# An expert layer computed for every token, against one routed, sorted by expert and gathered back

## The chip, the cores and the metric

The kernel runs on one core of a Trainium2 chip. The metric is the device time of one execution in microseconds (us), from one launch that computes the whole two-layer block.

## The reference

Input x is 16 sequences of 256 tokens by 256 features, float32. The block is a chain of four residual parts, each on a layer norm of x:

```python
x = x + L0_attn(layernorm(x))      # 16 heads of 16, causal, RoPE
x = x + L0_ffn(layernorm(x))       # silu(gate) * up, 1024 wide, then down
x = x + L1_attn(layernorm(x))      # 16 query heads on 4 key/value heads
x = x + L1_ffn(layernorm(x))
# L1_ffn: scores = x @ Wg.T (8 experts), the two highest, softmax over these two
for e in range(8):
    h = silu(x @ W1[e].T) * (x @ W2[e].T)      # 176 wide
    y = y + w[..., e:e+1] * (h @ W3[e].T)      # w is zero but for two experts a token
```

So each token needs two of the eight experts; the reference computes all eight and weights six with zero.

## The kernel before, in words

All of x stays in SBUF as `x_res`. The program is four stages, one after another, with a barrier of all engines between them (`end_of_phase`): attention 0, feed-forward 0, attention 1 and feed-forward 1, the experts. Each stage's work is written out by hand as one queue for each engine; semaphores order them. TensorE multiplies float32r values: a float32 matrix is split into a rounded high part and the rest, and a product is three matmuls (high x high, high x low, low x high).

Attention 1 (`attention(1, ...)`, steps `pe_step1`, `act_step1`, `v_step1`, `p_step1`, `sp_step1`) works on one sequence a step, software-pipelined over several: at step t TensorE transposes queries and keys of t+2 (L271), does the main scores of t (L333, L336) and the scores for the maxima of t+1 (L285 to L298), projects t+3 (`pe_proj`, L242 to L260), transposes the divided output of t-1 (L386), does the values of t (L367), transposes the maxima (L311) and projects the output of t-1 (`pe_out`, L396, L242 to L244). VectorE ends a step with `v_oT` (L780), `v_m` (L756) and the residual add `v_res` (L786). Meanwhile SyncE loads the expert weights in 16 chunks into `wstage` and POOL splits them into `wff_hi` and `wff_lo` (`p_weights`, L891, L893). Steps in the middle are a hardware loop, the first and last ones written out.

Feed-forward 1 (`feed_forward(1, ...)`) treats the eight experts as one layer of 8 x 176 = 1408 hidden units, 11 chunks of 128, for blocks of 512 tokens: 8 blocks, 88 chunks. For each chunk TensorE does 12 matmuls of 512 columns for W1 and W2 (`pe_up`, L1253 to L1255), one that spreads the token's expert weights over the hidden units (`pe_w`, L1264) and, two chunks later, 12 of 256 columns down (`pe_down`, L1333 to L1336). ScalarE does silu and the high part, VectorE the two products (L1285, L1289) and the low part (L1293). The gate's scores (`pe_scores`, L1108 to L1110), the ranking (`v_rank`, `v_select`), the weights by tanh and their transpose (`pe_wT`) are done one block ahead inside the same stage.

```python
for m in range(NM):
    if blk_live(n):
        pe_up(pe, n, p, m)
        pe_w(pe, n, p, m)
    if m < LAG:
        pe_down(pe, n - 1, NM - LAG + m)
    else:
        pe_down(pe, n, m - LAG)
```

## Time and profile before

| | |
|---|---|
| median of 3 runs | 1480.09 us (1475.77 to 1483.6) |
| the profiled execution, its own time | 1471.26 us |
| its span, first to last instruction | 1469.5 us |
| mean granted TensorE clock | 0.901 of full |
| TensorE busy | 1375.5 us, 94% |
| VectorE, ScalarE, POOL busy | 51%, 36%, 20% |
| 8744 matmuls, 72.13 MB moved by DMA | |

The profile is one execution. Busy time of an engine is the sum of its instructions; a wait is the idle time ahead of an instruction, put down to the engine whose semaphore came last. A granted clock of 1.00 is 2.4 GHz, 0.50 is 1.2 GHz. A matmul's duration is modelled and overlaps the next one's, so the distance between two starts is the better price.

### The profile page before, as it was taken

What the parts mean: (1) busy time and instruction counts of PE and PEld (TensorE: products, weight loads), DVE (VectorE), ACT (ScalarE), POOL (GpSimd) and SP (SyncE); (2) the same over time, 40 slices, a digit from 0 to 9 for tenths busy, and PEclk for the clock granted to TensorE, in tenths of its full rate; (3) what the DMA queues carried; (4) which work ended last, traced back from release to release, by engine and by line L of the source; (5) the groups of instructions that cost most, each with busy time, mean ns of one, the idle gap of its engine ahead of it and who ended that gap; (6) DMA issues with size and microseconds to landing.
All of it is one profiled execution on the core that took longest, in us unless ns stands there. A gap on an engine that the chain in (4) does not pass through costs nothing.

```text
span 1469.5 us, 25054 instructions
## 1 busy us (share of the span) xinstructions
PE 1375.5 (94%) x8744; PEld 1070.1 (73%) x8744; DVE 750.2 (51%) x1574; ACT 525.8 (36%) x966; POOL 289.3 (20%) x425
## 2 busy tenths in 40 slices
PE   3989999999879999999879999988999999999998
PEld 2766667666657888888756777756777787777877
DVE  3566666766523544454333545425455555555543
ACT  2245555554434333333222434323233233232322
POOL 4244444444220000000032434310000000000000
PEclk8699999999868999999955868758999999999999
DMA  6344443443300000000021212200000000000000
GB/s 209 111 125 133 120 130 111 129 133 113 89 2 17 1 1 1 0 0 0 1 77 51 77 50 76 76 11 0 1 15 15 1 15 15 0 14 0 16 15 15
DMA packets 58786, 72.13 MB, mean 49 GB/s; under 512 B 11414, under 2 KB 50140, under 8 KB 58716
## 3 DMA queue, kind: packets, MB, share of 16 engines
q1 hardware_dynamic: 58716, 71.20, 16.2%
q8 instruction: 44, 0.72, 0.2%
q14 instruction: 26, 0.21, 0.0%
HBM read 45.46 MB, written 25.17 MB: 48 GB/s over the span
## 4 chain that ended last, share of the span: by engine, by line
PE 46%; DVE 2%; issue 1%; ACT 1%; POOL 0%; DVEq 0%; POOLq 0%
PE bank L1253 6%; PE bank L1254 6%; PE bank L1255 6%; PE bank L1333 4%; PE bank L1336 3%; PE bank L1335 3%; PE bank L1264 2%; PE bank L298 2%; PE bank L333 2%; PE bank L242 2%; PE bank L336 1%; PE bank L244 1%; PE bank L243 1%; PE bank L250 1%; PE bank L367 1%; PE bank L260 1%
## 5 line engine op out<-in xcount | busy, mean ns | idle before, releaser
L1253 PE MATMUL bank<-f_xF_hi,wff_hi 128*128 128x512 f32 x608 | 248.7, 409 | 1.4 <-DVE f_xF_lo L1152 1.4
L1254 PE MATMUL bank<-f_xF_lo,wff_hi 128*128 128x512 f32 x608 | 244.6, 402 | 0.0
L1255 PE MATMUL bank<-f_xF_hi,wff_lo 128*128 128x512 f32 x608 | 243.1, 400 | 0.0
L1285 DVE TENSOR_TENSOR f_hf<-bank,f_sg 128x512 f32<-128x512 f32 x152 | 105.0, 691 | 228.8 <-PE bank L1255 195.3
L750 DVE TENSOR_REDUCE a_negm<-bank 128x2 f32<-128x512 f32 (+1 forms) x240 | 162.8, 686 | 101.7 <-PE bank L298 101.5
L603 ACT ACTIVATE a_prob<-bank 128x512 f32<-128x512 f32 x240 | 141.9, 597 | 166.6 <-PE bank L333 138.0
L1277 ACT CAST f_h_hi<-f_hf 128x512 fp32r<-128x512 f32 x152 | 94.3, 620 | 291.4 <-DVE f_hf L1289 194.4
L1333 PE MATMUL bank<-wff_hi,f_h_hi 128*128 128x256 f32 x608 | 180.8, 297 | 0.3 <-DVE x_res L1385 0.3
L1336 PE MATMUL bank<-wff_hi,f_h_lo 128*128 128x256 f32 x608 | 171.6, 282 | 0.0
L1335 PE MATMUL bank<-wff_lo,f_h_hi 128*128 128x256 f32 x608 | 170.9, 281 | 0.0
L1293 DVE TENSOR_TENSOR f_h_lo<-f_hf,f_h_hi 128x512 fp32r<-128x512 f32 x152 | 105.4, 693 | 105.4 <-ACT f_h_hi L1277 105.4
L333 PE MATMUL bank<-a_Q,a_K 50*128 50x256 f32 (+3 forms) x640 | 155.1, 327 | 1.4 <-DMA a_Q<-a_msplit 0.8
L1271 ACT ACTIVATE f_sg<-bank 128x512 f32<-128x512 f32 x152 | 90.6, 596 | 172.8 <-PE bank L1255 172.4
L298 PE MATMUL bank<-a_K,a_Q 48*128 48x256 f32 (+1 forms) x640 | 148.4, 336 | 0.0
L333 PEld LDWEIGHTS bank<-a_Q,a_K 50*128 50x128 f32 (+1 forms) x640 | 107.2, 207 | 46.0 <-issue 31.5
L1255 PEld LDWEIGHTS bank<-f_xF_hi,wff_lo 128*128 128x128 f32 x608 | 116.4, 191 | 28.3
L1253 PEld LDWEIGHTS bank<-f_xF_hi,wff_hi 128*128 128x128 f32 x608 | 117.2, 193 | 24.5 <-DVE f_xF_lo L1152 1.8
L1333 PEld LDWEIGHTS bank<-wff_hi,f_h_hi 128*128 128x128 f32 x608 | 114.6, 188 | 24.6 <-issue 21.9
L1254 PEld LDWEIGHTS bank<-f_xF_lo,wff_hi 128*128 128x128 f32 x608 | 116.9, 192 | 21.1
L881 POOL TENSOR_SCALAR_AFFINE_SELECT a_prob<-a_prob 128x1024 f32<-128x1024 f32 x80 | 87.6, 1094 | 212.0 <-ACT a_prob L603 212.0
L1335 PEld LDWEIGHTS bank<-wff_lo,f_h_hi 128*128 128x128 f32 x608 | 115.2, 189 | 2.5
L298 PEld LDWEIGHTS bank<-a_K,a_Q 48*128 48x128 f32 x640 | 100.7, 209 | 18.5 <-issue 17.6
(136 smaller groups left out, 2255.9 us busy)
## 6 DMA issues: line engine op xcount, KB each, us to landing
scr<-a_split SPq DMA_DIRECT2D x64, 256.0 KB, 2.5
a_Q<-scr SPq DMA_DIRECT2D x240, 64.0 KB, 2.4
a_K<-scr SPq DMA_DIRECT2D x240, 64.0 KB, 2.5
wstage<-w_moe SPq DMA_DIRECT2D x16, 264.0 KB, 2.8
scr<-a_split SPq DMA_DIRECT2D x32, 128.0 KB, 1.8
out<-x_res SPq DMA_DIRECT2D x16, 256.0 KB, 2.2
x_res<-x_in SPq DMA_DIRECT2D x1, 3584.0 KB, 14.9
wstage<-w_ff SPq DMA_DIRECT2D x16, 192.0 KB, 2.5
```

Source lines behind the costliest of these rows:

```text
L298: mm = pe.matmul(o[:, i, :], R.Q[b:b + 48, p, sl, queries], R.K[b:b + 48, p, sl, keys], start=False, stop=True, skip_group_check=True)
L333: mm = pe.matmul(o, R.K[b:b + A.DEPTH, p, sl, keys], R.Q[b:b + A.DEPTH, p, sl, queries], start=True, stop=(L == 0))
L603: nc.scalar.activation(o, src, ACT.Exp, scale=float(HD) ** -0.5).then_inc(S.exps, 1)
L750: nc.vector.tensor_reduce(R.negm[:, p, j, c0:c0 + n], ps[bank][:, :].rearrange("p (h k) -> p h k", h=n), axis=AX.X, op=ALU.max, negate=Tru ...
L1253: pe.matmul(o[:, :], wh, xh, start=(c == 0), stop=False)
L1254: pe.matmul(o[:, :], wh, xl, start=False, stop=False)
L1255: mm = pe.matmul(o[:, :], wl, xh, start=False, stop=(c == NC - 1))
L1285: nc.vector.tensor_tensor(h, banks(p, m)[1][:, :], R.sg[:, turn(p, m), :], ALU.mult).then_inc(S.h_f32, 1)
L1293: nc.vector.tensor_tensor(R.h_lo[:, m % 4, :], R.hf[:, turn(p, m), :], R.h_hi[:, m % 4, :].bitcast(F32), ALU.subtract).then_inc(S.h_lo, 1)
L1333: pe.matmul(o, hi, w_down(wff_hi, m), start=(m == 0 and j % 2 == 0), stop=False, skip_group_check=True)
L1335: pe.matmul(o, hi, w_down(wff_lo, m), start=False, stop=False, skip_group_check=True)
L1336: mm = pe.matmul(o, lo, w_down(wff_hi, m), start=False, stop=(m == NM - 1 and j % 2 == 1), skip_group_check=True)
```

## The change: what it does

The last stage is replaced. Instead of all experts for all tokens:

1. **Routing, inside attention 1.** Two steps after a sequence's residual add, its layer norm, transposes, gate scores and ranks are computed (`routing`: `v_ln`, `p_ln`, `act_xn`, `pe_xT`, `act_hi`, `v_lo`, `pe_scores`, `v_rank`). Two matmuls on the 0/1 matrix `chosen` count, for each token and expert, how many tokens before it chose that expert (`pe_pos`); with running totals carried from sequence to sequence VectorE gets the row of each of a token's two copies (`v_index`), and POOL scatters the normed rows to DRAM (`x_sorted`, 4 indirect DMAs of 128 rows for each sequence). Each expert has its own region there. Attention 1 now ends 4 steps behind instead of 1.
2. **Table.** At the start of the last stage VectorE works out which expert and which rows each tile of 128 rows has (`v_table`). Sequences form two groups, of 10 and 6, with 47 and 31 tiles: 78 in all, whatever the data. Regions end with rows of zeros (`p_fill`, 8 indirect DMAs a group); tiles left over read spare rows that SyncE zeroed in feed-forward 0.
3. **78 tiles of one expert each** (`experts`). SyncE reads a tile's row from the table into a register and loads its 128 rows; TensorE reads two offsets into registers and takes the weights at these. Up is 6 matmuls with the tokens stationary and 352 weight columns moving, hidden units are transposed, down is 5 matmuls of 256 columns; the tile is written to `y_sorted`.
4. **Gathers.** When a group's tiles are stored, POOL gathers each token's two results, 64 indirect DMAs in all, and VectorE adds them to x with the token's weights. SyncE stores x at the end.

The order of the work on one tile, by engine: TensorE `up(i)`, two register loads, `hT(i-1)`, `down(i-2)`, `xT(i+2)`; ScalarE `silu(i)`, `hT(i-1)`, `y(i-2)`, `xT(i+2)`; VectorE `h(i)`, `hT(i-1)`, `xT(i+2)`.

The diff, cut to its core:

```diff
@@ pe_step1 @@
+                    if live(t - 4):
+                        pe.wait_ge(route.S.chain, (t - 4) * route.LINKS + 11)
                     pe_oN(pe, t - 1, 6, [0, 1])
...
+                    route.pe_xT(pe, t - 3, q, 7)
                 if live(t + 3):
                     pe_proj(pe, t + 3, q, 5, 0, E, S.qk_ps)
...
+                    route.pe_scores(pe, t - 3)
                 if live(t - 1):
+                    if live(t - 3):
+                        pe.wait_ge(route.S.chain, (t - 3) * route.LINKS + 1)
                     pe_oT(pe, t - 1, 6)
...
                     pe_out(pe, t - 1, 6)
+                if live(t - 3):
+                    if live(t - 1):
+                        pe.wait_ge(S.residual, t)
+                    route.pe_pos(pe, t - 3)
@@ v_step1 @@
+                if live(t - 2):
+                    route.v_ln(dve, t - 2)
...
+                if live(t - 4):
+                    route.v_weights(dve, t - 4)
+                if live(t - 3):
+                    route.v_rank(dve, t - 3)
                 if live(t - 1):
                     v_oT(dve, t - 1, 6)
                 if live(t + 1):
                     v_m(dve, t + 1, 7)
                 if live(t - 1):
                     v_res(dve, t - 1, 6)
+                if live(t - 3):
+                    route.v_index(dve, t - 3, q)
@@ p_step1 @@
+                if live(t - 3):
+                    route.p_scatter(pool, t - 3, 1 - p)
+                for g, (_, b) in enumerate(GROUPS):
+                    if isinstance(t, int) and t - 3 == b - 1:
+                        route.p_fill(pool, g)
@@ routing @@
+            def pe_pos(pe, s):
+                pe.wait_ge(S.chain, s * LINKS + 7)
+                chosen = R.chosen[:, :, :].rearrange("p j e -> p (j e)")
+                pe.matmul(ps[6][:, NS:2 * NS], maskb[:, 0, :], chosen, start=True, stop=True)
+                pe.matmul(ps[6][:, 2 * NS:3 * NS], R.oneb, chosen, start=True, stop=True)\
+                    .then_inc(S.pos_ps, 1)
@@ experts, TensorE @@
+                def offsets(i):
+                    return (eng.value_load(R.table[0:1, 0, i:i + 1], min_val=0, max_val=(NEXP - 1) * UP1),
+                            eng.value_load(R.table[0:1, 1, i:i + 1], min_val=0, max_val=(NEXP - 1) * E))
...
+                for i in range(NTILES + 2):
+                    if i < NTILES:
+                        up(i, at[i][0])
+                    if i + 1 < NTILES:
...
+                        at[i + 1] = offsets(i + 1)
+                    if 1 <= i <= NTILES:
+                        hT(i - 1)
+                    if i >= 2:
+                        down(i - 2, at[i - 2][1])
+                    if i + 2 < NTILES:
+                        xT(i + 2)
@@ experts, POOL @@
+                    for k in range(3):
+                        eng.wait_ge(S.stored[k], 16 * uses(last, k, 3))
+                    for n in range(first, end_item[g]):
...
+                        nc.gpsimd.indirect_dma_start(
+                            out=R.ring[:, n % 8, :], out_offset=None, in_=y_sorted[g],
+                            in_offset=bass.IndirectOffsetOnAxis(ap=R.index[:, w:w + 1].bitcast(U32), axis=0))\
+                            .then_inc(S.gathered[s % 2], 16)
```

TensorE's queue in the last stage, a chunk before (`f_xF` the tokens, `f_h` the hidden units, L1264 the spreading of weights):

```order
L1255 MATMUL bank<-f_xF_hi,wff_lo 128x512
L1264 MATMUL bank<-f_wT,f_sel 128x512 [waits f1_h_f32]
L1333 MATMUL bank<-wff_hi,f_h_hi 128x256 [waits f1_h_lo]
L1335 MATMUL bank<-wff_lo,f_h_hi 128x256
L1336 MATMUL bank<-wff_hi,f_h_lo 128x256
```

And from the end of a tile's up to the next tile's transposes in the change (`m_Q` holds the table, `m_xT` the tokens, `m_h` the hidden units, `m_xs` the rows loaded):

```order
L594 MATMUL bank<-wff_lo,m_xT_hi 128x352
L595 MATMUL bank<-wff_hi,m_xT_lo 128x352
L582 TENSOR_LOAD m_Q
L582 ISA x2
L583 TENSOR_LOAD m_Q
L583 ISA x2
L603 MATMUL bank<-ident,m_h 128x128 [waits e_hT_lo,e_h]
L603 MATMUL bank<-ident,m_h 128x128
L614 ISA [waits e_y,e_hT_lo]
L614 MATMUL bank<-wff_hi,m_hT_hi 128x256
```

What moved: matmuls of 512 columns that followed each other became groups of 352 and 256 with two loads into registers between them.

TensorE's queue at the end of a step of attention 1 before, the output projection (L396, L242 to L244) and the next step's first transpose (L271):

```order
L396 MATMUL bank<-bias_rows,ones_rows 128x256
L242 MATMUL bank<-wat_hi,a_oT_hi 128x256
L243 MATMUL bank<-wat_lo,a_oT_hi 128x256
L244 MATMUL bank<-wat_hi,a_oT_lo 128x256
L271 MATMUL bank<-ident,a_rot 128x128 [waits a1_rotated,a1_maxT_lo]
```

The same place in the change:

```order
L963 MATMUL bank<-bias_rows,ones_rows 128x256
L809 MATMUL bank<-wat_hi,a_oT_hi 128x256
L810 MATMUL bank<-wat_lo,a_oT_hi 128x256
L811 MATMUL bank<-wat_hi,a_oT_lo 128x256
L360 REGISTER_ALU [waits a1_residual]
L362 MATMUL bank<-m_K,maskb 128x16 [waits r_chain]
L363 MATMUL bank<-m_K 128x16
L838 MATMUL bank<-ident,a_rot 128x128 [waits a1_rotated,a1_maxT_lo]
```

What moved: between the projection and the next step stand two matmuls that wait for the residual add.

## Rows read from the trace of the kernel before

**Rows 1.** Busy time by stretch: attention 1 and the experts; columns named in the first line.

```profile
core 0: us, PE busy (x) PEld busy (x) DVE busy (x) ACT busy (x) POOL busy (x), PEclk, DMA share, GB/s
...
735.00:987.00 252.00, 235.26 (x1217) 170.47 (x1216) 107.75 (x303) 81.19 (x188) 81.63 (x126) 0.64 0.20 59
987.00:1469.00 482.00, 471.51 (x2488) 373.55 (x2488) 249.38 (x499) 139.04 (x241) 19.16 (x42) 0.97 0.03 10
```

**Rows 2.** Timeline of TensorE in the expert stage: start us, duration us, what.

```profile
1043.26 0.39 PE L1254 MATMUL bank<-f_xF_lo,wff_hi 128*128 128x512 f32 x1
1043.49 0.40 PE L1255 MATMUL bank<-f_xF_hi,wff_lo 128*128 128x512 f32 x1
1043.82 0.50 PE L1264 MATMUL bank<-f_wT,f_sel 64*128 64x512 f32 x1
```

**Rows 3.** Timeline of VectorE in attention 1: five of its 16 residual adds.

```profile
792.71 0.69 DVE L786 TENSOR_TENSOR x_res<-bank,x_res 128x512 f32<-128x512 f32 x1 [1.20 <-PE bank L244]
810.90 0.69 DVE L786 TENSOR_TENSOR x_res<-bank,x_res 128x512 f32 x1 [1.24 <-PE bank L244]
...
837.62 0.69 DVE L786 TENSOR_TENSOR x_res<-bank,x_res 128x512 f32 x1 [0.84 <-PE bank L244]
848.45 0.69 DVE L786 TENSOR_TENSOR x_res<-bank,x_res 128x512 f32 x1 [0.86 <-PE bank L244]
...
986.38 0.69 DVE L786 TENSOR_TENSOR x_res<-bank,x_res 128x512 f32<-128x512 f32 x1 [2.17 <-PE bank L244]
```

**Rows 4.** Busy time by stretch, columns as in rows 1: three stretches of attention 1.

```profile
740.00:760.00 20.00, 15.24 (x52) 11.23 (x53) 6.87 (x20) 5.12 (x13) 7.67 (x14) 0.50 0.31 93
793.00:811.00 18.00, 18.00 (x79) 13.01 (x77) 6.64 (x20) 5.18 (x12) 5.15 (x8) 0.50 0.18 53
838.00:849.00 11.00, 10.61 (x80) 7.84 (x80) 6.90 (x20) 5.32 (x13) 5.29 (x9) 1.00 0.28 84
```

**Rows 5.** Timeline of TensorE: four transposes and their successor, at each clock.

```profile
867.74 1.11 PE L250 MATMUL bank<-ident,a_rot 128*128 128x128 f32 x4
868.78 0.47 PE L333 MATMUL bank<-a_Q,a_K 48*128 48x128 f32 x1
...
882.62 0.65 PE L250 MATMUL bank<-ident,a_rot 128*128 128x128 f32 x4
883.21 0.32 PE L333 MATMUL bank<-a_Q,a_K 48*128 48x128 f32 x1
```

**Rows 6.** Timeline of TensorE: the last of 24 score matmuls, and what follows.

```profile
1033.98 0.25 PE L1110 MATMUL bank<-wg_hi,f_xF_lo 128*128 128x8 f32 x1
1034.09 0.25 PE L1108 MATMUL bank<-wg_hi,f_xF_hi 128*128 128x8 f32 x1
...
1034.62 0.78 PE L1253 MATMUL bank<-f_xF_hi,wff_hi 128*128 128x512 f32 x1
1035.19 0.63 PE L1254 MATMUL bank<-f_xF_lo,wff_hi 128*128 128x512 f32 x1
1035.62 0.63 PE L1255 MATMUL bank<-f_xF_hi,wff_lo 128*128 128x512 f32 x1
```

**Rows 7.** Timeline of VectorE: dependent operations of the ranking.

```profile
1001.48 0.42 DVE L1183 TENSOR_REDUCE f_rank<-f_gt 128x32 f32<-128x256 f32 x1
1001.93 0.18 DVE L1186 TENSOR_SCALAR f_halfsel<-f_rank 128x32 f32<-128x32 f32 x1
1002.15 0.19 DVE L1191 TENSOR_TENSOR f_tz<-f_halfsel,f_sc 128x32 f32<-128x32 f32 x1
```

**Rows 8.** Source-line rows: duration ns min/median/max, first and last start; then the DMA's KB and landing us.

```profile
L1398 SPq DMA_DIRECT2D out<-x_res x16: 378/380/426, 1072.2 to 1466.7; - x16
...
L786 DVEq FUSED_REGOPS  x20: 64/64/99, 111.5 to 935.7; - x20
...
out<-x_res SPq DMA_DIRECT2D x16, 256.0 KB, 2.2
```

**Rows 9.** Groups by line: busy us and mean ns of one, on 256 columns.

```profile
L619 ACT CAST a_oT_hi<-bank 64x256 fp32r<-64x256 f32 x16 | 5.8, 365 | 29.6 <-PE bank L386 29.6
L737 DVE TENSOR_TENSOR a_split<-bank,a_split 128x256 fp32r<-128x256 f32 x16 | 6.8, 425 | 8.1 <-ACT a_split L580 7.7
```

More of the change, by code:

```diff
@@ L56, with __init__, token_groups @@
 WB_CHUNK = (2 * INTER0 * NC + INTER0 // P * E) // NSEQ
-WD_CHUNK = (2 * INTER1 * NC + INTER1 // P * E) // NSEQ
-WMAX = WD_CHUNK * NSEQ
+UP1 = NC * 2 * HID
+REST = HID - P
+WD_MAIN = NEXP * (UP1 + E)
+WD_TAIL = NEXP * E
+WD_CHUNK = (WD_MAIN + WD_TAIL) // NSEQ
+WM_CHUNK, WT_CHUNK = WD_MAIN // NSEQ, WD_TAIL // NSEQ
+WMAX = max(WB_CHUNK * NSEQ, WD_MAIN)
+GROUPS = ((0, 10), (10, NSEQ))
+class Group:
+    def __init__(self, row, tile, seqs):
+        self.row, self.tile, self.seqs = row, tile, seqs
+        tokens = (seqs[1] - seqs[0]) * T
+        self.cap = tokens + P
+        self.tiles = (2 * tokens - NEXP) // P + NEXP
+        self.rows = NEXP * self.cap + self.tiles * P
+def token_groups():
+    out, row, tile = [], 0, 0
+    for seqs in GROUPS:
+        out.append(Group(row, tile, seqs))
+        row, tile = row + out[-1].rows, tile + out[-1].tiles
+    return out
+TOKENS = token_groups()
+NTILES = sum(g.tiles for g in TOKENS)
+SORTED = sum(g.rows for g in TOKENS)
+MOST = max(g.tiles for g in TOKENS)
 def cols(start, size):
@@ L194, in attention @@
+        def attention(L, region, route=None):
             A = Attn(L)
@@ L1004, in attention @@
                         sp=sp_step0 if L == 0 else sp_step1, ln=S, ln_tiles=NSEQ * NT, ln_smalls=NSEQ * 4,
-                        v_ln=v_ln, p_ln=p_ln, ahead=3 if L == 0 else 4, behind=2 if L == 0 else 1)
+                        residual=S.residual, v_ln=v_ln, p_ln=p_ln, ahead=3 if L == 0 else 4, behind=2 if L == 0 else 4, first=2 if L == 0 else 6)
         def first_ln(eng, engine, old, new):
@@ L1019, in run_attention @@
             step, ahead, behind = layer[engine], layer["ahead"], layer["behind"]
-            first = behind + behind % 2
+            first = layer["first"]
             end = (NSEQ - ahead) // 2 * 2
@@ L1392, in sp_step @@
             def sp_step(sp, n, p):
-                if moe and blk_live(n - 1):
-                    dst = out.rearrange("b (j p) e -> p (b j) e", p=P)
-                    for r in range(2):
-                        sp.wait_ge(S.residual, (n - 1) * 2 + r + 1)
-                        tiles = cols(BT * (n - 1) + 2 * r, 2)
-                        sp.dma_start(dst[:, tiles, :], x[:, tiles, :]).then_inc(S.stored, 16)
+                return
             def prep_first(engine, eng):
@@ new lines, in build @@
+        RM.hT_lo = rm("hT_lo", [P, 2, E], F32R)
+        RM.y = rm("y", [P, 3, E])
+        rm("pad", [P, (24 * 1024 - 18816) // 4])
+        RM.Q = rm("Q", [P, 2, 8, T])
+        RM.K = rm("K", [P, 2, 8, T])
+        keep = RM.Q[:, 0, 6:8, :].rearrange("p h t -> p (h t)")
+        RM.table = keep[:, 0:3 * NTILES].rearrange("p (v i) -> p v i", v=3).bitcast(I32)
+        at = 3 * NTILES
+        RM.rows = keep[:, at:at + 4 * NSEQ]
+        RM.index = RM.rows.bitcast(I32)
+        RM.weights = keep[:, at + 4 * NSEQ:at + 8 * NSEQ]
@@ new lines, in build @@
+        RM.ring = RM.K[:, 0, :, :]
+        scratch = RM.Q[:, 1, 6:8, :].rearrange("p h t -> p (h t)")
+        RM.load, RM.each, RM.until = (scratch[:, 8 * k:8 * k + 8] for k in range(3))
+        RM.expert = scratch[:, 24:24 + MOST]
+        RM.shift = scratch[:, 128:128 + 4 * NSEQ]
+        RM.local = scratch[:, 24 + MOST:24 + 2 * MOST]
+        RM.big = RM.Q[:, 1, 4:6, :].rearrange("p h t -> p (h t)")
+        RR = Names()
+        RR.xn = [RM.Q[:, p, 4:6, :] for p in range(2)]
+        RR.xT_hi, RR.xT_lo = (RA.K[:, p, 4:6, :].rearrange("p h t -> p (h t)") for p in range(2))
@@ new lines, in build @@
+        small = RM.K[:, 1, 6:8, :].rearrange("p h t -> p (h t)")
+        RR.st = small[:, 0:12].rearrange("p (j n) -> p j n", j=NT)
+        RR.mv = small[:, 12:16].rearrange("p (j n) -> p j n", j=NT)
+        RR.rs = small[:, 16:20].rearrange("p (j n) -> p j n", j=2)
+        RR.nmr = small[:, 20:22]
+        RR.apart, RR.th = small[:, 22:24], small[:, 24:26]
+        RR.both = small[:, 32:64].rearrange("p (m j e) -> p m j e", m=2, j=NT)
+        RR.rank = small[:, 64:80].rearrange("p (j e) -> p j e", j=NT)
@@ L1508, in build @@
+        RR.oneb = small[:, 184:248].bitcast(BF16)
+        RR.lower = small[:, 248:249]
+        RR.zeros = RA.split[:, 1, 1, 0:E].bitcast(F32)
+        RR.fill, RR.lane = RM.fill, RM.lane
+        RR.rows, RR.weights, RR.ends, RR.base, RR.carry = RM.rows, RM.weights, RM.ends, RM.base, RM.carry
         A0 = attention(0, RA)
         F0 = feed_forward(0, RF)
-        A1 = attention(1, RA)
-        F1 = feed_forward(1, RF)
+        route = routing(RR)
+        A1 = attention(1, RA, route)
+        RR.residual = A1["residual"]
@@ L1514, in build @@
+        X1 = experts(RM, route)
         raw0 = RA.v[:, :, :, :, :].rearrange("p a j h d -> p (a j h d)")
```

794 lines of the change are left out of this document (587 added, 207 removed).

## The prediction

> **What bounds it now.** I read the stretches first, one row per stage, for busy time and granted clock. The last stage, the experts computed for every token, is 482 us of the 1469.5 us span, TensorE busy 98% of it at nearly full clock [rows 1]. The matmul rows say how it is filled: 512-column matmuls start 0.23 us apart without a pause, and a matmul with a wait ahead of it costs 0.1 us more [rows 2]. So this stage is TensorE streaming, 88 chunks of 12 matmuls of 512 columns, 12 of 256 and one selector. The second attention layer is the other stage touched. Its rate is read from the residual adds, one a step: 18.2 us a step while the clock is 0.50, 10.8 us while it is 1.00 [rows 3, 4]. In both states TensorE is busy 96 to 100% of the step and VectorE 6.6 to 6.9 us of it, so TensorE's queue sets the step and the clock sets its length. The reader is to see that the clock here is 0.64 on average, against 0.97 in the last stage.
>
> **Streaming saved.** Now 78 tiles of 128 rows: per tile 6 matmuls of 352 columns, 5 of 256 and 4 transposes. That is 3,400 columns a tile where a chunk has 9,700 (482/88 = 5.5 us a chunk), 78 x 3,400 against 88 x 9,700: only a third of the streaming has to stay. What the tile costs beside it decides.
> At full clock: 352 columns are 352/512 of 0.233 = 0.16 us, six make 0.96; five of 256 make 0.58; four transposes 0.59 [rows 5], split in two groups, so 0.1 more; heads of the up and down groups 0.2; the four register instructions after the loads 0.26 at 0.064 each [rows 8]. Sum 2.7 us.
> At half clock: 512 columns start 0.43 apart [rows 6], so six of 352 make 1.77, five of 256 make 1.07, transposes 1.04 [rows 5] and 0.2, heads 0.4, registers 0.26. Sum 4.74 us.
>
> **The two register loads.** Between the up matmuls of a tile and its next transposes TensorE's queue now holds two loads of an offset from SBUF, and hT, down and the next transposes are queued behind them. The trace has no such load. From below, a register instruction takes 0.064 us; from above, a transfer lands 2.2 us after its issue [rows 8]. I take 0.38 us each, the nearest row: SyncE's DMA issue, also one sequencer instruction that reaches outside its queue. The first load starts while the last up matmul still runs, which gives back one matmul: 0.16 or 0.3 us. A tile is then 2.7+0.76-0.16 = 3.3 us at full clock and 4.74+0.76-0.3 = 5.2 us at half.
> The Trainium skill, DMA: Bandwidth & Descriptors, Latency and other measured facts, puts the floor of a tensor_load near 600 ns; with that a tile would be 0.44 us longer and the whole 34 us. No row here shows it.
>
> **Other engines of a tile.** ScalarE copies 3 times 256 columns (0.37 us) and does one silu: 1.4 us. VectorE subtracts twice 256 columns (0.42) and multiplies 176 and 48: 1.4 us [rows 9]. SyncE issues two transfers, 0.76 us, and one load. All lie beside TensorE's 3.3 us or more; loads are four tiles ahead, landing 2.2 us. If TensorE got down to 2 us a tile, ScalarE and SyncE would be next.
>
> **Head and tail of the stage.** The table of tiles is 20 linked VectorE operations before anything else can start: 15 small at 0.22 us and 5 on 376 elements at about 0.55 (0.45 for 256) [rows 7] = 6 us; then load, transfer, transposes, split: 5 us. The second table comes at tile 4, 28 links, 9 us, of which about 5 are not covered by the tile's slack. After the last tile: 4 us to drain it, 2.6 to store it, then 24 gathers by POOL, one after another, since they need every store; last landing, adds and output 6 us. A gather's price is not in the trace: from below SyncE's issue, 0.38 us, from above 2.2 us if each had to land; I take 1.0 us, between them, since POOL makes up 128 addresses: 24 us. The other 40 gathers lie beside 31 tiles. Sum beside the tiles: 11+5+4+2.6+24+6 = 53 us. The stage is 53+78 x 5.2 = 459 us at half clock, 53+78 x 3.3 = 310 us at full, against 482 [rows 1].
>
> **Routing in the second attention layer.** Per step TensorE gets 4 transposes (0.6 at full, 1.05 at half clock), 12 score matmuls at 0.11 us [rows 6], doubled at half (1.3, 2.6), and two position matmuls (0.5, 0.65). The second order piece shows that the position matmuls, the last of the step, wait for the residual add: about 0.4 us until the last matmul has ended (its duration, [rows 2]) and 0.69 us of add [rows 3], in which TensorE stands idle and the next step is queued behind. Before, that add lay beside the next step. With the heads: +3.9 us at full, +5.8 us at half clock. VectorE gets 6.1 us: statistics 1.25, low part 0.7, rank 2.0, index 1.85, weights 0.3; 6.9+6.1 = 13 us, under TensorE's 15 or 24, but the rank chain now stands ahead of the subtraction that the output projection waits for, 0.7 us more at full clock. ScalarE and POOL stay below the step: POOL 5.3+1.5+1+4 scatters.
> In the 15 steps between the first and last add (193.7 us [rows 3]) this is 15 x 5.8 = 87 us at half clock. At the present mix (28% of the 252 us at full clock, 6.6 steps) it is 8.4 x 5.8+6.6 x 4.6 = 79 us. If the full-clock steps are lost, 6.6 x 7.36 = 48 us more: 135 us.
> Three steps are added at the end. Two carry only routing, one dependent chain through all engines, about 10 us each; then 12 scatters and fills by POOL before the barrier, at 1.0 us: 34 us in all. The fills of the first ten sequences, the 10 MB of spare rows written during the first feed-forward (DMA idle there) and the extra 128 weight columns a step are covered.
>
> **Which clock.** The clock was 1.00 in the dense stage and fell to half right after 24 matmuls of 8 columns [rows 2, 6]. In the attention layer it stays at half from 741 us past 811 us although TensorE is busy up to 100%, at narrower matmuls [rows 4]. Per step the new attention streams the same columns in a longer time, and a tile streams 3,900 columns in 3.3 us at full clock, half of the time, where the dense stage streams nearly all of it. So I take half clock for both stages.
> The Trainium skill, TensorE: Matmul & The Clock Gate, Why this matters for your kernels, warns of matmuls with M<512 whose bursts are broken by waits: the clock then keeps falling back. The tile's 352 and 256 columns with loads between are such. By that rule the sum is the 1617 us below; by the full clock of the dense rows it would be the 1408 us of the first rival.
>
> **Sum.** 1471.3 us, the profiled execution's own time, +135+34-23 = 1617 us. The median of the runs shown is 0.6% above that execution; I forecast **1620 us**. This case's own range, with loads of 0.1 to 0.8 us, is 1560 to 1690.
>
> **Rivals.**
> - Clock kept (other side: faster). The tile runs at full clock and attention keeps its mix: 79+30-172 = -63, 1408 us. For it: dense K=128 matmuls are what held 1.00 in the last stage. Against: the idle loads. It decides from a tile under about 3.8 us, with attention's +109: 53+78p < 373. Chance 0.22.
> - Experts at full clock, attention at half: 169-172 = -3, 1468 us, no change. Chance 0.13.
> - Attention keeps its mix, experts at half: 109-23 = +86, 1557 us. Chance 0.10.
> - Loads become the bound, at 1.3 us each: a tile 7.0 us, stage 599, +117+169: 1757 us. For it: they stand alone in the queue. Against: nothing in the trace, only the near row. At the 2.2 us of a landing it would be 1897. Chance 0.15.
> - The change can't fail to do what it says: tile counts are fixed at 78 and the routing runs in any case.
> The forecast has 0.40.
>
> **Numbers.** The range 1420 to 1740 us leaves out the lower part of the first rival and the upper of the load rival. This kernel's runs can't tell less than 0.5% from no change. Faster takes the first rival and half of the second (0.28), same 0.04, slower the rest (0.68). Since both signs are held, the likeliest case's own range stands above.
>
> **What would show it.** In the changed profile: granted clock near 0.5 in both stages; tiles 5.2 us apart, with two loads of 0.4 us between up and hT; attention adds 22 to 24 us apart, with a gap ahead of the position matmuls; POOL the releaser of the last 30 us. A tile at 3.3 us or a clock near 1 in the expert stage proves me wrong.

## The result and the profile after

The changed kernel takes 1431.84 us (median of 10 runs, 1425.34 to 1435.89) where the kernel before takes 1482.73 us beside it (10 runs, 1474.56 to 1488.74): ratio 0.9656, 95% interval 0.9631 to 0.9682, 3.4% faster. The forecast was 1620 us and slower, so its sign is wrong. The profiled execution has a span of 1425.7 us, 43.8 us less than before.

Busy time by stretch of the changed kernel: two of attention 1, its tail with the barrier, two of the tiles, the gathers.

```profile
core 0: us, PE busy (x) PEld busy (x) DVE busy (x) ACT busy (x) POOL busy (x), PEclk, DMA share, GB/s
735.00:831.00 96.00, 88.94 (x370) 64.87 (x370) 40.73 (x114) 29.19 (x66) 36.47 (x71) 0.50 0.20 58
831.00:1140.00 309.00, 258.16 (x1128) 192.96 (x1127) 155.78 (x559) 78.69 (x184) 151.47 (x231) 0.51 0.20 62
1140.00:1183.00 43.00, 14.15 (x73) 11.56 (x73) 14.69 (x51) 7.88 (x20) 8.41 (x9) 0.62 0.21 68
1183.00:1207.00 24.00, 18.91 (x100) 15.42 (x100) 14.74 (x56) 9.09 (x27) 0.00 (x0) 0.86 0.24 77
1207.00:1384.00 177.00, 173.67 (x993) 134.61 (x994) 97.92 (x303) 94.73 (x265) 37.90 (x40) 1.00 0.41 125
1384.00:1425.70 41.70, 1.66 (x9) 1.01 (x7) 10.46 (x25) 0.80 (x3) 23.36 (x24) 0.55 0.59 186
```

Read the clock column first. Attention 1 is at 0.50 and 0.51, with hardly a full-clock stretch where before there were some [rows 1, 4]. The tiles are at 1.00 for 177 us, TensorE 98% busy. The one was forecast, the other was not.

Timeline of VectorE in attention 1: the first residual add, two in the middle, the last of the 16 (first number: start us).

```profile
787.00 0.69 DVE L1379 TENSOR_TENSOR x_res<-bank,x_res 128x512 f32<-128x512 f32 x1 [1.20 <-PE bank L811]
...
900.09 0.69 DVE L1379 TENSOR_TENSOR x_res<-bank,x_res 128x512 f32 x1 [1.55 <-PE bank L811]
924.20 0.69 DVE L1379 TENSOR_TENSOR x_res<-bank,x_res 128x512 f32 x1 [1.56 <-PE bank L811]
...
1114.94 0.69 DVE L1379 TENSOR_TENSOR x_res<-bank,x_res 128x512 f32<-128x512 f32 x1 [2.16 <-PE bank L811]
```

The adds are 24.1 us apart and 15 steps take 327.9 us, where 193.7 us were read before [rows 3]: +134. TensorE's row of the position matmul shows the wait that stands where the two pieces of order put it:

```profile
900.91 0.19 PE L362 MATMUL bank<-m_K,maskb 128*128 128x16 bf16 x1 [0.97 <-DVE x_res L1379]
```

Timeline of TensorE, one tile, between its transposes of the rows (L578) and those of the next tile (lines in between left out):

```profile
1289.87 0.44 PE L578 MATMUL bank<-ident,m_xs 128*128 128x128 f32 x2
...
1290.95 0.32 PE L595 MATMUL bank<-wff_hi,m_xT_lo 128*128 x1
1291.28 0.41 PE L603 MATMUL bank<-ident,m_h 128*128 128x128 f32 x2
...
1292.50 0.44 PE L578 MATMUL bank<-ident,m_xs 128*128 128x128 f32 x2
```

This tile is 2.63 us; most are 2.6 to 2.8, 2.68 on average. The six up matmuls start 0.16 us apart, and from the last of them to the transposes of h, where the two loads stand in the queue, it is 0.33 us. The loads themselves, by source line on TensorE's sequencer (duration ns min/median/max):

```profile
L582 PEldq TENSOR_LOAD <-m_Q x78: 296/302/548, 1164.3 to 1378.4; - x78
L582 PEldq FUSED_REGOPS  x78: 151/151/167, 1164.8 to 1378.8; - x78
L582 PEldq SEQ_ASSERT  x78: 18/18/28, 1165.1 to 1379.0; - x78
```

So a load is 0.30 us and what follows it 0.17, twice a tile; with the gaps between them a load comes every 0.6 us. Of that the array sees only a part. In the tile above the sequencer, which hands TensorE's instructions to the array, starts the first load at 1289.9 us, when the transposes of the rows are only beginning, and ends the second one's register work at 1291.1, beside the six up matmuls (the first and the last of these instructions):

```profile
L582 PEldq TENSOR_LOAD <-m_Q x1: 308/308/308, 1289.9 to 1289.9; - x1
L583 PEldq SEQ_ASSERT  x1: 18/18/18, 1291.1 to 1291.1; - x1
```

POOL's last fill ahead of the barrier, VectorE's first instruction behind it, and POOL's first and last gather behind the last tile:

```profile
1149.89 0.96 POOL L434 DMA_INDIRECT x_sorted<-a_split,m_Q  x1 [0.30 <-issue]
1388.69 0.94 POOL L748 DMA_INDIRECT m_K<-y_sorted,m_Q  x1 [24.93 <-DMA y_sorted<-m_y]
...
1418.11 0.95 POOL L748 DMA_INDIRECT m_K<-y_sorted,m_Q  x1 [0.30 <-DVE x_res L709]
```

```profile
1157.57 0.55 DVE L713 MEMSET m_h<- 128x256 f32 x2 [21.83 <-POOLq L225]
```

L225 is the drain at the barrier: 6.7 us from the end of the last fill. The balance: attention 1 with its tail ends at 1157.6 instead of 987.2, +170; from there to the end it is 268 us instead of 482, -214; together -44, the difference of the spans.

### The profile page after: what moved, and what is told of

Same layout as the page of the kernel before. It is cut to its first block and busy times, and to the rows that moved or that the text cites. A ratio compares the mean times of both kernels' runs of the same rounds, so it can differ in the third digit from the quotient of the medians.

```text
span 1425.7 us, 25383 instructions
## 1 busy us (share of the span) xinstructions
PE 1216.4 (85%) x7714; PEld 939.6 (66%) x7714; DVE 731.9 (51%) x1893; ACT 526.8 (37%) x1102; POOL 446.9 (31%) x633
## 5 line engine op out<-in xcount | busy, mean ns | idle before, releaser
L1484 POOL TENSOR_SCALAR_AFFINE_SELECT a_prob<-a_prob 128x1024 f32<-128x1024 f32 x80 | 87.6, 1095 | 176.4 <-ACT a_prob L1190 176.3
L865 PEld LDWEIGHTS bank<-a_K,a_Q 48*128 48x128 f32 x640 | 103.6, 215 | 20.6 <-issue 20.2
L1776 PE MATMUL bank<-f_xF_hi,wff_hi 128*128 128x512 f32 x256 | 103.5, 404 | 1.4 <-DVE f_xF_lo L1739 1.4
L1777 PE MATMUL bank<-f_xF_lo,wff_hi 128*128 128x512 f32 x256 | 102.0, 398 | 0.0
L1778 PE MATMUL bank<-f_xF_hi,wff_lo 128*128 128x512 f32 x256 | 102.0, 398 | 0.0
L809 PE MATMUL bank<-wat_hi,a_xT_hi 128*128 128x256 f32 x256 | 95.4, 373 | 5.7 <-DVE wat_lo L2190 3.8
L426 POOL DMA_INDIRECT x_sorted<-m_Q,m_K x64 | 63.7, 995 | 102.6 <-DVE m_K L405 88.0
L934 PE MATMUL bank<-a_prob,a_v 128*32 128x128 f32 (+1 forms) x1280 | 81.0, 378 | 9.7 <-POOL a_prob L1484 9.3
L810 PE MATMUL bank<-wat_lo,a_xT_hi 128*128 128x256 f32 x256 | 85.0, 332 | 0.0
L811 PE MATMUL bank<-wat_hi,a_xT_lo 128*128 128x256 f32 x256 | 84.7, 331 | 0.0
L1833 PE MATMUL bank<-wff_hi,f_h_hi 128*128 128x256 f32 x256 | 71.6, 280 | 0.4 <-DVE x_res L1873 0.4
L1835 PE MATMUL bank<-wff_lo,f_h_hi 128*128 128x256 f32 x256 | 71.5, 279 | 0.0
```

What stands on the lines that cost most here:

```text
L809: pe.matmul(out_, lhs[0], rhs[0], start=start, stop=False)
L810: pe.matmul(out_, lhs[0], rhs[1], start=False, stop=False)
L811: return pe.matmul(out_, lhs[1], rhs[0], start=False, stop=stop)
L865: mm = pe.matmul(o[:, i, :], R.Q[b:b + 48, p, sl, queries], R.K[b:b + 48, p, sl, keys], start=False, stop=True, skip_group_check=True)
L934: mm = pe.matmul(o, R.v[:, p, kt, h, :], rhs, start=(kt == 0), stop=(kt == 1), skip_group_check=True)
L1484: nc.gpsimd.affine_select(out=v, in_=v, compare_op=ALU.is_ge, fill=0.0, base=0, pattern=[[0, 8], [1, P]], channel_multiplier=-1)\
```

## The experiments

Spans and step rows are of each run's profiled execution. Each ratio is to the kernel before as measured beside that run, so ratios compare better than medians. For attention 1 the time of 15 steps (first to last residual add) is the measure that the rest of the kernel doesn't blur.

| run | median us | ratio to before, interval | attention 1, 15 steps, us |
|---|---|---|---|
| before | 1482.73 | | 193.7 |
| the change | 1431.84 | 0.966 (0.963 to 0.968) | 327.9 |
| e1_fixed | 1409.77 | 0.952 (0.946 to 0.958) | |
| e2_loads6 | 1629.57 | 1.100 (1.093 to 1.107) | |
| e3_loads10 | 1832.93 | 1.238 (1.231 to 1.246) | |
| e4_narrow | 1468.22 | 0.991 (0.986 to 0.995) | |
| e5_pos | 1412.11 | 0.954 (0.946 to 0.961) | 312.7 |
| e6_score4 | 1422.64 | 0.959 (0.952 to 0.966) | 320.6 |
| e7_light | 1395.81 | 0.940 (0.933 to 0.947) | 296.2 |
| e8_split12 | 1431.27 | 0.963 (0.954 to 0.972) | |
| e9_spread | 1410.39 | 0.944 (0.928 to 0.960) | 301.9 |
| e10_light_spread | 1394.44 | 0.939 (0.930 to 0.948) | 287.5 |
| e11_tail | 1403.19 | 0.946 (0.937 to 0.955) | |
| e12_both | 1381.95 | 0.934 (0.924 to 0.944) | 305.7 |
| e13_wait | 1529.74 | 1.035 (1.031 to 1.040) | 252.2 |
| e14_work | 1557.12 | 1.055 (1.049 to 1.060) | 278.3 |
| e15_both | 1575.47 | 1.066 (1.061 to 1.071) | 286.4 |

### The two register loads and the clock of a tile

```diff
 def offsets(i):                                  # e1_fixed
-    return (eng.value_load(...), eng.value_load(...))
+    return 0, 0
```

> Leaves out the choice of the expert on TensorE: every tile is multiplied with the weights of expert 0, at constant offsets, so the two register loads a tile are gone; nothing else changes. Theory (the loads run in TensorE's sequencer beside the six up matmuls, the array is kept full): only the pause of about 0.3 us a tile ahead of the first down step can go, tile 2.63 to 2.3-2.6 us, at most 78 x 0.3 = 23 us, 1408 to 1430 us. Rival (the loads are exposed at 0.38 us each, as the prediction had it, and the clock hides it): tile 2.63 - 0.76 = 1.9 us, 57 us less, 1375 us. Second rival (fixed offsets change nothing, the 0.3 us is a matmul head): 1430 us.

```profile
1291.07 0.44 PE L578 MATMUL bank<-ident,m_xs 128*128 128x128 f32 x2
...
1292.15 0.32 PE L594 MATMUL bank<-wff_hi,m_xT_lo 128*128 128x352 f32 x1
1292.31 0.38 PE L602 MATMUL bank<-ident,m_h 128*128 128x128 f32 x2
```

Measured 1409.8 us. The transposes of h now start 0.16 us after the last up matmul instead of 0.33, and the tile is 2.33 us instead of 2.63: two loads cost 0.3 us a tile, 78 times 23 us, and the run is 22 us shorter. The theory holds: of the 1.2 us that the two sequences last, the matmuls already queued hide all but 0.3.

```diff
 def offsets(i):                                  # e2_loads6: 2 times, e3_loads10: 4 times
+    for _ in range(2):
+        eng.value_load(R.table[0:1, 0, i:i + 1], ...)
+        eng.value_load(R.table[0:1, 1, i:i + 1], ...)
     return (eng.value_load(...), eng.value_load(...))
```

> Six register loads a tile on TensorE instead of two (four extra whose values nobody uses), in front of the two real ones. By the trace a load and its two register instructions take about 0.6 us of the sequencer, so four more are 2.4 us; two take 1.2 us of a tile of 2.63 us. Theory (hidden up to the sequencer's slack, and the clock holds only while the array is busy nearly all the time): the array stands idle 1.5 to 2.4 us a tile, and if the clock stays full the tile is 4.2 to 5.0 us, +120 to +185 us, 1555 to 1615 us; if the clock falls to half, 2.4 us of idle beside 4.4 us of matmuls, 6 us a tile, about 1690 us. Rival (loads cost nothing on TensorE, they overlap fully): 1430 us.

> Ten register loads a tile on TensorE (eight extra, unused). Eight more are 4.8 us of sequencer. Theory (serial sequencer, clock lost with an idle array): tile 2.3 + 5.5 = 7.8 us at full clock, or 4.2 + 5.5 = 9.7 us at half clock, so 1830 or 1980 us; the granted clock of the stage tells which, and with the run of six loads it shows at what busy share the clock falls. Rival (loads overlap with each other or with matmuls): under 1600 us.

Two transposes of tiles 5.2 us apart in e2_loads6, the last two up matmuls, and the pause ahead of h:

```profile
1292.32 0.69 PE L578 MATMUL bank<-ident,m_xs 128*128 128x128 f32 x2
...
1293.98 0.49 PE L597 MATMUL bank<-wff_lo,m_xT_hi 128*128 x1
1294.27 0.49 PE L598 MATMUL bank<-wff_hi,m_xT_lo 128*128 x1
1295.55 0.66 PE L606 MATMUL bank<-ident,m_h 128*128 128x128 f32 x2 [0.78 <-issue]
...
1297.50 0.69 PE L578 MATMUL bank<-ident,m_xs 128*128 128x128 f32 x2
```

The same pause in e3_loads10:

```profile
1296.42 0.66 PE L606 MATMUL bank<-ident,m_h 128*128 128x128 f32 x2 [3.80 <-issue]
```

And the stretch 1250 to 1350 us of the tiles, e2_loads6 and e3_loads10 (columns as above):

```profile
1250.00:1350.00 100.00, 69.98 (x282) 55.28 (x280) 24.64 (x76) 26.64 (x75) 0.00 (x0) 0.71 0.16 51
```

```profile
1250.00:1350.00 100.00, 55.49 (x193) 44.47 (x191) 16.96 (x52) 18.55 (x52) 0.00 (x0) 0.59 0.11 35
```

Measured 1629.6 and 1832.9 us. From six loads to ten the whole run grows by 203 us, 78 x 4 loads: 0.65 us of the sequencer for each with its register work, once nothing hides it. The mean clock falls too: 1.00 with two loads, 0.71 with six, 0.59 with ten, with the array now idle in every tile. These are mixtures of the two levels: in e2_loads6 stretches of 10 us have between 0.50 and 0.83, and tiles lie 4.5 to 6.2 us apart. The tile shown runs at half clock (0.29 us between up matmuls instead of 0.16).

The theory holds in kind, that idle time costs clock, but its sizes don't fit as well. e2_loads6 lies between the 1555 to 1615 us forecast for full clock and the 1690 for half, as its clock does. e3_loads10 meets the 1830 us forecast for full clock although its clock was mostly half, so the 1980 us for half clock counted as added what overlaps in part. "They overlap fully" falls. The 5.2 us tile of the prediction is what four loads more make of it.

```diff
-eng.matmul(o, hi, wh, ...)                       # e4_narrow: 352 columns, 6 a tile
+for k in range(2):
+    u = o[:, k * HID:(k + 1) * HID]              # 176 columns, 12 a tile
+    ...
+    eng.matmul(u, hi, w[:, bass.ds(at + c * G2 + k * HID, HID)], ...)
```

> Each up matmul of 352 columns is split in two of 176: twelve a tile instead of six, the same columns and the same result. Theory (what holds the full clock is that the array is busy, not the width of a matmul): clock stays 1.00; six more matmuls at most 0.03 us each, tile 2.65 to 2.8 us, 1432 to 1446 us. Rival (narrow matmuls are what the attention layer is throttled for): the clock falls to half, tile 4.4 us or more, 1570 us or more.

```profile
1250.00:1350.00 100.00, 94.22 (x670) 79.90 (x668) 42.48 (x131) 45.37 (x127) 9.53 (x10) 1.00 0.31 95
```

Measured 1468.2 us, a tile of 3.1 us, clock 1.00. So matmuls of 176 columns hold the clock, and the rival falls. They also stream the columns of the tile of the change in a longer time, as the prediction had it for its tile, and that did not lower the clock. The price was under-sized: a matmul of 176 columns follows the one before at 0.11 us where half of 0.16 would be 0.08, 12 x 0.11 = 1.32 against 0.96, and the loads, with more instructions for the sequencer, show 0.1 us more.

### What sets a step of attention 1

e5_pos moves the position matmuls (and index, scatters) to the front of the next step; e9_spread puts the rest of the ranking and the position matmuls beside the next step's projection.

```diff
 # e5_pos, pe_step1
     pe_qkT(pe, t + 2, 0, 7)
+    if live(t - 4):
+        if live(t - 2): pe.wait_ge(S.residual, t - 1)
+        route.pe_pos(pe, t - 4)
...
     pe_out(pe, t - 1, 6)
-    if live(t - 3):
-        if live(t - 1): pe.wait_ge(S.residual, t)
-        route.pe_pos(pe, t - 3)
```

> The two position matmuls (and with them the index work of VectorE and the scatters) move from the end of a step of attention 1 to the front of the next, so that they no longer wait for the residual add of their own step. Theory (attention 1 is TensorE work at half clock plus this wait): the wait of 0.8 to 1.0 us a step goes, adds 23 us apart instead of 24, 14 x 0.9 = 13 us, 1412 to 1422 us, clock still half. Rival (the gap is what costs attention 1 its full clock): full-clock stretches return as before the change, adds 19 to 20 us apart on average, 1350 to 1385 us. Second rival (the wait only moves, to the transposes of the divided output behind VectorE's index work): 1430 us.

> Same work, another order in attention 1: VectorE copies the scores and goes straight on to the low part that the output projection waits for; the rest of the ranking, the position matmuls and the index work come in the next step, beside the projection, where VectorE stood idle for 4 us; ScalarE's normalised rows for routing and the scatters move with it. Theory (besides TensorE's own work, a chain through VectorE of some 3.2 us of ranking between the scores and the output projection sets the step, which is why the two runs with less TensorE work gained so little): the waits of TensorE ahead of L953, L963 and the position matmuls, 1.8 us a step, go; 22 us a step instead of 24, about 27 us off, 1400 to 1408 us, clock half. Rival (only the wait for the residual add mattered): as in the run e5_pos, 1412 us. Second rival (the scatters and ScalarE's rows come too late and hold the queue): 1425 us or more.

```profile
868.02 0.69 DVE L1379 TENSOR_TENSOR x_res<-bank,x_res 128x512 f32<-128x512 f32 x1 [1.72 <-PE bank L811]
891.57 0.69 DVE L1379 TENSOR_TENSOR x_res<-bank,x_res 128x512 f32 x1 [1.55 <-PE bank L811]
```

Those are two adds of e5_pos, 23.55 us apart; 15 steps are 15 us shorter and the run 20 us, 1412.1, inside the forecast. But only half of it is the wait that the theory spoke of: the first eleven steps gain 7.6 us, 0.7 each, and another 7.4 us come from the twelfth alone, 25.3 us in the change and 17.9 here. In that step of the change TensorE waits 7.2 us for POOL, which masks the probabilities (L1484) only behind four scatters and the eight fills of the first group, the last at 1062.5 us:

```profile
1062.54 0.96 POOL L434 DMA_INDIRECT x_sorted<-a_split,m_Q  x1 [0.30 <-issue]
...
1065.29 1.10 POOL L1484 TENSOR_SCALAR_AFFINE_SELECT a_prob<-a_prob 128x1024 f32<-128x1024 f32 x1
```

```profile
1066.44 1.51 PE L934 MATMUL bank<-a_prob,a_v 128*32 128x256 f32 x16 [7.16 <-POOL a_prob L1484]
```

Below, e8_split12 gives the first group two sequences more, and there the long step is the fourteenth, 24.9 us, with a wait of 10.0 us for the same line; its twelfth takes 18.1. e5_pos has the fills a step later and no such wait. The clock of its middle steps stays at half.

In e9_spread a step is 21.4 or 22.8 us in turn, and in every second one there is a short stretch at the higher clock, which the change has nowhere between 850 and 950 us:

```profile
866.00:870.00 4.00, 3.75 (x25) 3.26 (x25) 2.33 (x13) 0.47 (x2) 0.00 (x0) 0.84 0.00 0
910.00:914.00 4.00, 3.94 (x25) 3.36 (x25) 2.23 (x12) 0.47 (x2) 0.00 (x0) 0.79 0.00 0
```

15 steps take 26 us less than in the change and 11 us less than in e5_pos, 0.7 us each. How much of this is the ranking chain and how much those stretches isn't separated, and the median, 1410.4 us (1391.6 to 1417.6), can't be told from that of e5_pos. So the cost of the ranking chain is not shown.

```diff
 # e6_score4, pe_scores (e7_light: only c == 0, one transpose in pe_xT instead of 4,
 # and the order of e5_pos; e10_light_spread: the same work in the order of e9_spread)
-    pe.matmul(o, hi, gh, start=(c == 0), stop=False)
-    pe.matmul(o, hi, gl, start=False, stop=False)
-    mm = pe.matmul(o, lo, gh, start=False, stop=(c == NC - 1))
+    mm = pe.matmul(o, hi, gh, start=(c == 0), stop=(c == NC - 1))
```

> Leaves out the low parts in the gate's scores: 4 score matmuls a step of attention 1 instead of 12. Theory (the steps are TensorE work at half clock, a score matmul of 8 columns costs 0.21 us there): 8 x 0.21 = 1.7 us a step off, 15 steps, 26 us, 1400 to 1410 us, clock still half. Rival (the run of narrow score matmuls is what keeps the clock down): stretches at full clock return, 1340 to 1375 us. Second rival (VectorE's rank chain sets the step, not TensorE): under 5 us off, 1427 us or more.

> Takes nearly all of routing's work from TensorE in attention 1: 1 transpose a step instead of 4, 2 score matmuls instead of 12, and the position matmuls at the front of the next step as in the run of that name; leaves out the rest of the scores, so tokens go to other experts, in tiles of the same number. Theory (of the 134 us the steps grew by, some 85 are routing's work at half clock, some 50 the full-clock stretches lost): work off is 0.8 + 2.1 + 0.9 us at half clock, 3.8 us a step, 57 us, and if the full-clock stretches return another 50: 1375 us with the clock still half all through, about 1325 us if the mix of before returns. Rival (the clock is free of what routing does, as VectorE now sets the step): steps above 22 us, 1400 us or more.

> The order of e9_spread and the lighter routing of e7_light (1 transpose and 2 score matmuls a step on TensorE, the rest left out). Theory (with the ranking out of the way TensorE's queue sets the step again, so work taken from it counts in full): 0.8 + 2.1 us a step less than e9_spread, 19 us a step, 44 us off, 1355 to 1365 us, less if the full-clock stretches of before return. Rival (something else of VectorE sets the step): no shorter steps than e7_light, 22.4 us, 1390 to 1396 us.

Here my theory of attention 1 failed twice. e6_score4 takes 1.7 us of matmuls from a step and gains 0.5; e7_light takes 3.8 and gains 2.1. In the change TensorE waits 1.7 us a step in this part (12.1 us in seven steps). The waits of TensorE between 831 and 1000 us (us in total, times, longest) show where it goes, the change first, then e6_score4, e7_light and e10_light_spread:

```profile
PE bank L362 <- DVE x_res L1379: 6.4, 7, 1.0
PE bank L953 <- DVE m_K L338: 3.5, 7, 0.6
PE bank L963 <- DVE a_oT_lo L1373: 2.2, 7, 0.4
```

```profile
PE bank L951 <- DVE m_K L336: 9.4, 7, 1.7
PE bank L360 <- DVE x_res L1377: 7.2, 8, 1.0
PE bank L961 <- DVE a_oT_lo L1371: 5.7, 7, 1.2
```

```profile
PE bank L952 <- DVE m_K L337: 12.6, 7, 1.9
PE bank L962 <- DVE a_oT_lo L1372: 6.5, 7, 1.2
```

```profile
PE bank L956 <- DVE m_K L337: 14.2, 8, 2.5
```

L953, L951, L952 and L956 are the transposes of the divided output, which need the bank that VectorE still has to copy the scores from; VectorE comes to that copy only behind its last maximum and the rotation. So beside TensorE's queue stands a chain through VectorE nearly as long: work taken from the one is given back as a wait for the other. e10_light_spread frees the end of it (no wait ahead of the projection is left) and reaches 20.9 us a step, not the 19 expected, with 1.8 us of the wait ahead of L956. Its whole run, 1394.4 us, is no shorter than that of e7_light, 1395.8, as its rival had said: the 15 steps are 8.7 us shorter, but they start 5 us later in this execution, and from the last add to the barrier it is 46.3 us instead of 42.3. In all three the granted clock from 831 to 1000 us is 0.51 to 0.53.

### Where the full-clock stretches of attention 1 went

These three are the kernel before with a pause, narrow matmuls, or both added. The wait that e14_work shows is the one with which `pe_oT` begins anyway, put ahead of the new matmuls.

```diff
 # e13_wait, end of pe_step1
     pe_out(pe, t - 1, 6)
+    pe.wait_ge(S.residual, t)
+    plain(pe)                                    # one semaphore increment
 # e14_work, ahead of pe_oT (e15_both has both)
+    pe.wait_ge(S.divided, t * 2)
+    for _ in range(12):
+        pe.matmul(ps[6][:, 0:8], wat_hi[:, 0:P], wat_hi[:, 0:8], start=True, stop=True)
```

> The kernel before, with one more wait and no more work: at the end of a step of attention 1 TensorE waits for the residual add of its own step, as it does in the changed kernel. Theory (a pause of about 1 us a step is enough to lose the full-clock stretches of the second attention layer): all steps at half clock, 19 us apart, 15 x 1 us and 50 us of lost clock, 60 us over before, ratio 1.04. Rival (the stretches at full clock stay, the pause costs itself): 10 to 15 us over before, ratio 1.01.

> The kernel before, with 12 narrow matmuls more a step of attention 1 (8 columns each, their result is overwritten and used by nobody) and no further wait. Theory of the pause (only idle time loses the clock): the stretches at full clock stay, 12 x 0.11 to 0.21 us a step, 20 to 35 us over before, ratio 1.02. Rival (narrow matmuls lose it): all steps at half clock, 20.7 us apart, 85 us over before, ratio 1.06.

> The kernel before, with the wait of e13_wait and the 12 narrow matmuls of e14_work. If either loses the full clock, all steps are 21.7 us apart, 100 us over before, ratio 1.07. If it takes both, this is the only one of the three that does; if neither, the steps keep their mix and it is 35 to 50 us over before, ratio 1.03.

The stretch 835 to 935 us of the kernel before, of e13_wait and of e14_work:

```profile
835.00:935.00 100.00, 97.65 (x561) 71.16 (x554) 49.05 (x139) 36.90 (x88) 36.82 (x58) 0.73 0.22 65
```

```profile
835.00:935.00 100.00, 92.92 (x409) 67.19 (x408) 36.77 (x102) 28.10 (x65) 28.30 (x45) 0.53 0.18 54
```

```profile
835.00:935.00 100.00, 100.00 (x435) 75.41 (x433) 32.57 (x89) 24.60 (x58) 25.78 (x40) 0.50 0.15 45
```

Either loses all or most of it. The pause alone makes the 15 steps 58 us longer. TensorE's waits for the residual add sum to 18.9 us there and to 0.8 before, so some 18 us are the pause itself and 40 the clock. The narrow matmuls alone make each step 20.6 us and the 15 steps 85 us longer: 12 x 0.21 = 2.5 us a step or 38 us are their own, the other 47 us are the clock, with TensorE shown 100% busy. Both together give 93, not 58 + 85: the clock is lost once. The theory that only idle time loses it falls with e14_work. Whether it is the narrowness or any added work was not tried: there is no run with 12 wide matmuls in their place. For the change this says that of its +134 us some 40 to 47 are lost clock, and it fits with that that e5 to e10 brought back no more than short stretches (0.50 to 0.54 from 831 to 1000 us), since each left a pause or narrow work in the steps. A step with neither was not tried, so this last part is argued, not shown.

### The seams between the stages

```diff
-GROUPS = ((0, 10), (10, NSEQ))                   # e8_split12
+GROUPS = ((0, 12), (12, NSEQ))
```

> The first token group takes 12 sequences instead of 10, the second 4 instead of 6; still 78 tiles, 55 and 23. Behind the last tile 16 gathers are left instead of 24, the other 48 have to lie beside 23 tiles. Theory (the tail is POOL issuing gathers 1.25 us apart, and 23 tiles x 2.63 = 60 us hold 48 x 1.25 = 60 us just so): 8 x 1.25 = 10 us off, 1418 to 1424 us. Rival (the gathers beside the tiles don't fit, or slow the tiles' own transfers): 1428 to 1440 us.

POOL's gathers of e8_split12, the first of the first group and the first of the last 16:

```profile
1337.15 1.00 POOL L748 DMA_INDIRECT m_K<-y_sorted,m_Q  x1 [180.32 <-DMA y_sorted<-m_y]
...
1401.40 1.23 POOL L748 DMA_INDIRECT m_K<-y_sorted,m_Q  x1 [0.38 <-DVE x_res L709]
```

Measured 1431.3 us, no gain: the 48 gathers take 64 us, 1.34 apart with the waits for VectorE's adds between them, and the last down matmul is over at 1391 us. The wait for the last store was traded for one for POOL; the rival holds. Nor was the price for POOL paid only here: the fills of this larger group held TensorE up in attention 1, as said above. (One of the four runs took 2879 us; nothing here explains it.)

```diff
 # e11_tail
-GROUPS = ((0, 10), (10, NSEQ))
+GROUPS = ((0, 11), (11, NSEQ))
 # p_step1: p_fill(pool, 1) goes; experts, pool(eng):
+    route.p_fill(eng, len(TOKENS) - 1)
 # block of VectorE, ahead of end_of_phase(dve, 3):
+    X1["first_table"](dve)
 # experts, dve(eng): the second table, one operation a tile
-    if i == 4: n = v_table(eng, n, 1)
+    if 4 <= i < 34: next(more, None)
```

> Only the seams between the stages: the eight fills of the second group are issued after the barrier instead of ahead of it; VectorE makes the first table ahead of the barrier, beside the scatters; it makes the second table one operation a tile; the first group has 11 sequences instead of 10. Theory (these stand one after another on the path): fills 8 x 1.25 = 10 us, table 6.5 us, the stall at the second table about 5 us, 4 gathers fewer behind the last tile 5 us: 26 us off, 1400 to 1410 us. Rival (POOL's drain, not the fills, sets the barrier, and the gathers are POOL-bound as in e8_split12, so that only table and stall count): 11 us off, 1420 us.

> e9_spread and e11_tail together, the whole computation. If the two are independent their gains add: 27 + 26 = 53 us off 1432, 1375 to 1385 us.

e11_tail measures 1403.2 us and its span is 25.8 us below that of the change, where 26 were expected; of it 10.7 us lie between the last add and VectorE's first instruction behind the barrier (31.9 us instead of 42.6), the rest is not split further. TensorE's wait for POOL behind the first group's fills is still there (7.7 us). e12_both computes everything and measures 1381.95 us, inside the forecast, 6.6% below before (interval 5.6 to 7.6%), and so 3.3% below the change, each by its ratio to before. POOL's first fill of the second group in e12_both, now behind the barrier:

```profile
1130.35 0.96 POOL L437 DMA_INDIRECT x_sorted<-a_split,m_Q  x1 [6.79 <-POOLq L225]
```

The drain of 6.8 us stays: it follows the last scatter now.

## Why the prediction was wrong

- **Which clock: the step that failed.** "So I take half clock for both stages" holds for attention 1 and not for the tiles. The step had two reasons: attention's half clock at 96 to 100% busy [rows 4], read as a property of narrower matmuls, and a tile that streams its 3,900 columns in 3.3 us. The tiles run at 1.00. e4_narrow answers both: half the width, and the same columns in 3.1 us, still 1.00. What lowers it is the array standing idle in each tile (0.71 and 0.59 in e2_loads6 and e3_loads10). With 2.65 us for 5.2 in the sum, 78 x 2.55 = 199 us go, and 1617 becomes 1418 us, beside 1427.7 us of the profiled execution.
- **The rule taken for the tiles.** The prediction leaned on the row on thin M of the Trainium skill, TensorE: Matmul & The Clock Gate, section Why this matters for your kernels. That row is for products with M under 512 that wait for a DMA between their K-tiles (the blocks of the summed dimension); the prediction put the columns of one matmul in the place of M and the loads in the place of the DMA. The tiles of the change have no such waits, and their clock is 1.00. In the two runs with more loads the array does wait in every tile, and the clock goes back and forth between its levels, which agrees with the row.
- **The register loads.** Priced at 0.38 us each, standing in full but for one matmul. The instruction is 0.30 us, near that, but the whole sequence costs 0.65 us of the sequencer (e3_loads10 against e2_loads6). This is near the 600 ns that the Trainium skill, DMA: Bandwidth & Descriptors, section Latency and other measured facts, gives as the floor of a tensor_load. With their register instructions two loads were to cost a tile 0.76 - 0.16 + 0.26 = 0.86 us and cost 0.3 (e1_fixed), for when the sequencer starts them the array still has some 1.2 us of transposes and up matmuls before it. The mechanism was right and the cover was mis-sized; the rival of loads at 1.3 us falls.
- **Streaming.** Without the loads and their register instructions the sum at full clock makes a tile 2.43 us; it is 2.33. Within it two terms missed against each other: the four transposes take 0.33 us instead of 0.69, the down matmuls with their head 0.95 instead of 0.68. This and the loads made a tile 3.3 instead of 2.63 us, 52 us of the stage.
- **Head and tail of the stage.** 53 us were said. The table took 6.5 us (6 said), the start of the tiles 5.4 (5), the second table held the tiles up for 7 (5; two tiles come after 8.5 and 4.0 us instead of 2.7), everything behind the last down matmul took 40 (36.6): 59 us, and with 78 x 2.68 the stage's 268. A gather comes every 1.25 us where 1.0 was taken between 0.38 and 2.2.
- **Attention 1.** +135 us in 15 steps said, +134 measured, and that this is so near is in part luck. A middle step is 24.3 us, 6.1 above the 18.2 of half clock, where 5.8 were said. The wait for the residual add is there, 0.97 us, but the waits behind VectorE add 0.8 us. The lost clock of 48 us is borne out in size by e13_wait and e14_work, 40 and 47. "The fills of the first ten sequences ... are covered" failed: they cost one step 7.2 us, a term that the sum had at nothing, while the steps in which the pipeline empties came out shorter. Nor was the rest TensorE's work alone, as e6_score4 and e7_light show: VectorE's chain, which the prediction had noted as 0.7 us, stands just behind it.
- **The tail of attention 1.** 34 us said. From the last add to the barrier it is 42.6 us where it was 0.8, +41.8: a scatter or fill comes every 1.27 us instead of 1.0, and POOL's drain of 6.7 us was not in the sum. The stage's end moved by only 170 us because its first add came 5.7 us earlier in this execution; among all runs that add lies between 781 and 800 us.
- **The rivals.** "Experts at full clock, attention at half" (0.13) is the case that came. Its 1468 us held the tile of 3.3 us, 52 us too much, and so it was called no change. The first rival's inequality, 53+78p < 373 with attention's lesser loss, becomes 53+78p < 313 with the full 169 us: a tile under 3.3 us decides, and 2.63 is well under it.

## What to carry to other kernels

Take the clock of a new stage neither from a neighbouring stage nor from a busy share. Ask of it separately whether the array will stand idle (0.2 us a tile in e4_narrow did no harm, 0.8 us and more in e2_loads6 did) or be fed with very narrow matmuls, and forecast both levels with a chance each. Instructions of the sequencer ahead of a wait (a load into a register, a semaphore) cost only what they last beyond the matmuls already queued at that point, so compare those two times there. When work taken from the bounding engine gives back little, look at its waits: the next chain was nearly as long. And when an engine off the path gets a burst of work, as POOL with its eight fills, look for what stands behind the burst in its queue: here it was the mask that TensorE needed.

## What was not expected of the hardware

- TensorE shown 100% busy for 200 us stays at 0.50 (e14_work, from 790 us on), while at 94% busy it holds 1.00 (e4_narrow).
- A load into a register is 0.30 us, but with its register work 0.65 us of the sequencer; 1.2 us of two such loads cost the array only 0.3 us.
- An indirect transfer costs POOL 0.95 us to issue and 1.25 to 1.27 us to the next, scatter, fill and gather alike, and the drain behind them another 6.7 us.
- A matmul of 8 columns costs as much as one of 256 at half clock, 0.21 us; one of 176 costs 0.11 at full, as much as the 0.12 of 256.
